# One more tile of each softmax row sum added by GpSimd instead of TensorE, in three attentions

## The chip, the cores and the metric

The kernel runs on one core of a Trainium2 chip. Five engines work in parallel, each through its own list of instructions, and wait for each other only by counters (semaphores): TensorE (PE, matmuls; PEld is its weight load), VectorE (DVE), ScalarE (ACT), GpSimd (POOL) and SyncE (SP, which issues transfers). The metric is the device time of one execution in microseconds (us); before the change the median of 3 runs is 1062.59 us, from 1061.31 to 1064.09.

## The reference, cut to what matters

An image of 32 x 32 positions and 384 channels goes through four layers, each added to its input after a group norm: an attention with pooled queries, keys and values and relative positions (layer 0), a mixture of four experts (layer 1), an attention with relative positions (layer 2) and a plain attention (layer 3). All three attentions have 12 heads of 32 channels over 1024 positions, and what the change touches is the softmax:

```
# layers 0 and 2
attn = einsum('bqc,bkc->bqk', qf * scale, kf)
attn = attn.reshape(B*nh, H, W, H, W) + rel_h[:, :, :, :, None] + rel_w[:, :, :, None, :]
attn = softmax(attn.reshape(B*nh, H*W, H*W), axis=-1)
o = attn @ vf
# layer 3
attn = softmax(einsum('bhnd,bhmd->bhnm', q, k) * scale, axis=-1)
out = einsum('bhnm,bhmd->bhnd', attn, v)
```

The softmax divides the exponentials of a row by their sum over all 1024 keys. The change is in who adds up that sum.

## The kernel before, in words

**Blocks and tiles.** An attention runs over 6 blocks (`BLOCKS`): 3 groups of four heads, times 2 halves of 512 queries. A block runs over 8 key tiles of 128 keys (`KT`), t = 0 to 7. For a tile TensorE computes the scores of the four heads into PSUM banks 0 to 3 (`scores`, one matmul per head in layer 3, two in the relative layers 0 and 2), keys on the partitions. ScalarE turns them into exponentials, two heads at a time (`weights`, L1114 to 1125), and TensorE multiplies these with the values and adds up over the tiles in bank 4 (`weigh`, L789). Between the scores TensorE also computes a second copy of the next block's scores, queries on the partitions (`max_tile`); VectorE takes their maxima (L1314), which go back into the scores as one more row of the queries, so that the exponentials don't overflow.

**Where the exponentials lie.** Tile 0 of a block has a buffer of its own (`first_slots`, alternating by block). Tiles 1 to 7 go through a ring (`ring_slots`, L164) of 3 buffers in layer 0, 4 in layer 2 and 5 in layer 3. Before ScalarE writes a ring buffer again it waits until GpSimd has added the tile that lay there (L1121 to 1123), if that was one of the added tiles.

**The row sums.** A block's sum over the keys is made in two parts. GpSimd adds tiles 1 to `ADDED[l]` into tile 0, one 128 x 2048 add each (L497 to 505); each waits for its tile's exponentials and for the add before it. TensorE then sums over the partitions with a matrix of ones into bank 5 (`total`, L802): first the tiles that GpSimd doesn't add, then tile 0, which holds the added ones. In blocks 0 to 4 `ADDED` is 6, 6 and 5 (layers 0, 2, 3), in the last block `ADDED_LAST` is 4, 4 and 3.

**The order on TensorE** is written out by hand. `between(b, t)` (L827) stands in the middle of tile t's scores: at t = 0 it weighs tile 7 of the block before and calls `total` for that block's tiles above `ADDED`; at t = 2 it calls `total` for that block's tile 0, which waits for `added`, GpSimd's count. TensorE works in order, so everything behind that call waits too. In the last block the calls of t = 0 stand ahead of the tile, and its own tiles above `ADDED_LAST` are summed one by one.

**After the sums.** ScalarE copies bank 5 out (L1138), SP moves one row per head into a small tile, VectorE inverts it (`invert_small`, L1411), SP brings it back and spreads it over the partitions (L420 to 424). VectorE multiplies each block's output with it (L1439) and, in layer 0 alone, adds the queries (`add_queries`, L1419). It does so for blocks 0 to 4 one after the other, once the maxima of the last block are done, with `invert_small(4)` ahead of block 4's multiplication. `output` (L885) on TensorE starts when these five are done (`o_ready`); the last block's sums are inverted directly (L1443).

Of the kernel before, what the change touches and what calls it, by code (L numbers as in the profile page):

```python
# [46 lines left out]
KT = TOK // P  # L47
# [8 lines left out]
TAPS = 9  # L56
PE_TAPS = 2

ADDED = {0: 6, 2: 6, 3: 5}
ADDED_LAST = {0: 4, 2: 4, 3: 3}  # L60
MAX_TILES = GH * QT * NHALF
EARLY = 6
# [15 lines left out]
def build(nc, x_in, params_in, wqkv_in, wproj_in, vbias_in, rel_in, fc1_in, fc2_in, fc2b_in,  # L78
          router_in, ident_in, ident16_in, center_in, average_in, same_group_in, onehot_in,
          expert_in, out):  # L80
    with ExitStack() as ctx:
# [117 lines left out]
        def ring_at(b, t):  # L199

            return (KT - 1) * b + t - 1

        def prob(l, b, t):

            return first_slots[b % 2] if t == 0 else ring_slots[l][ring_at(b, t) % len(ring_slots[l])]
# [7 lines left out]
        def inverses_count(l, b):  # L213

            return (BLOCKS - 1) * NTH[l] + b

        def added(l, b):

            return ADDED_LAST[l] if b == BLOCKS - 1 else ADDED[l]

# [267 lines left out]
        def _(pool):  # L488
# [5 lines left out]
            def attention(l):  # L494

                lay = L[l]
                for b in range(BLOCKS):  # L497
                    for t in range(1, added(l, b) + 1):
# [3 lines left out]
                        else:  # L502
                            pool.wait_ge(lay["added"], ADDED[l] * b + t - 1)
                        nc.gpsimd.tensor_tensor(prob(l, b, 0), prob(l, b, 0), prob(l, b, t), ALU.add)\  # L504
# [37 lines left out]
        def _(pe):  # L542
            def mm(o, lhs, rhs, start, stop):
                return nc.tensor.matmul(o, lhs, rhs, start=start, stop=stop, skip_group_check=True)  # L544
# [118 lines left out]
            def low_group_ready(l, g):  # L663

                if l == 0:
                    n = CH + g
                    for i in range(2):
                        pe.wait_ge(L[0][f"low_placed{i}"], 16 * LOW_PLACES * ((n + 2 - i) // 2))

            def max_tile(l, b, n):  # L670

                lay = L[l]
                j, tq, h = n // (NHALF * QT), n // NHALF % QT, n % NHALF
                if MAX_TILES * b + n >= 2:
                    pe.wait_ge(lay["max_read"], MAX_TILES * b + n - 1)
                if l == 0 and b and b % NHALF == 0 and n == 0:
                    group_ready(0, b // NHALF)
                mm(banks[:, bank_of_maximum(l, b, n), :], qa[0:3 * HD, b, j, chunk(tq)],
                   ka[0:3 * HD, b // NHALF, j, half(h)], True, True).then_inc(lay["max_full"], 1)

            def max_rows(l, b):

                pe.wait_ge(L[l]["negmax_ready"], b + 1)
                if b >= 2:
                    pe.wait_ge(sums_read, inverses_count(l, b - 1))
                for j in range(GH):
                    for tq in range(QT):
                        at = j * QT + tq
                        last = mm(banks[HD * j:HD * j + HD, 5, chunk(tq)],
                                  negmax[:, at:at + 1].to_broadcast([P, HD]), ident16[:, :], True, True)  # L690
                last.then_inc(L[l]["rows_full"], 1)
# [72 lines left out]
            def attention(l):  # L764
# [13 lines left out]
                def scores(b, t, j):  # L778
                    if j % 2 == 0 and 2 * KT * b + 2 * t >= 2:
                        pe.wait_ge(lay["probs_ready"], 2 * KT * b + 2 * t - 1 + j // 2)  # L780
                    last = mm(banks[:, j, :], ka[0:3 * HD + 1, b // NHALF, j, chunk(t)],
                              qa[0:3 * HD + 1, b, j, :], True, not rel)
                    if rel:
                        last = mm(banks[:, j, :], kb[:, b // NHALF, j, chunk(t)],
                                  qb[:, b, j, :], False, True)
                    if j % 2:
                        last.then_inc(lay["scores_ready"], 1)

                def weigh(b, t):  # L789

                    pe.wait_ge(lay["probs_ready"], 2 * KT * b + 2 * t + 2)
                    if t == 0 and b >= 1:
                        pe.wait_ge(lay["o_raw"], b)
                    for j in range(GH):
                        last = mm(banks[HD * j:HD * j + HD, 4, :], values[:, b // NHALF, t, HD * j:HD * j + HD],
                                  prob(l, b, t)[:, j, :], t == 0, t == KT - 1)
                    if t == 0:
                        last.then_inc(lay["first_used"], 1)
                    elif t == KT - 1:
                        last.then_inc(lay["out_full"], 1)  # L800

                def total(b, t, start, stop):  # L802

                    if start and b < BLOCKS - 1:
                        pe.wait_ge(lay["rows_read"], b + 2)
                    elif start:
                        pe.wait_ge(sums_read, inverses_count(l, b))
                    if stop:
                        pe.wait_ge(lay["added"], ADDED[l] * b + added(l, b))
                    for j in range(GH):  # L810
                        last = mm(banks[HD * j:HD * j + HD, 5, :], ones[:, :], prob(l, b, t)[:, j, :], start, stop)
                    if stop:
                        last.then_inc(sums_full, 1)

                def maxima(b, t):

                    if t == KT - 1:
                        return [(b + 2, n) for n in range(EARLY)] if b + 2 < BLOCKS else []
                    at = EARLY + sum(MAX_AT[:t])
                    return [(b + 1, n) for n in range(at, at + MAX_AT[t])] if b + 1 < BLOCKS else []  # L820
# [6 lines left out]
                def between(b, t):  # L827

                    if t >= 1:
                        weigh(b, t - 1)  # L830
                        if b == BLOCKS - 1 and t - 1 > added(l, b):
                            total(b, t - 1, t - 2 == added(l, b), False)
                    elif b >= 1:
                        weigh(b - 1, KT - 1)
                        for u in range(ADDED[l] + 1, KT):
                            total(b - 1, u, u == ADDED[l] + 1, False)
                    if t == 2 and 1 <= b < BLOCKS - 1:
                        total(b - 1, 0, False, True)

                max_rows(l, 0)  # L840
                for n in range(EARLY):
# [6 lines left out]
                for b in range(BLOCKS):  # L848
                    for t in range(KT):
                        if t == KT - 1 and b + 1 < BLOCKS:  # L850
                            max_rows(l, b + 1)
                        if t == 0 and (b == BLOCKS - 1 or not rel):
                            between(b, t)
                        if t == 0:
                            pe.wait_ge(lay["rows_placed"], 16 * b + 16)
                        if t == 0 and b % NHALF == 0:
                            low_group_ready(l, b // NHALF)
                        tiles = maxima(b, t)
                        before, after, middle = SPREAD[rel][len(tiles)]
                        taken = iter(tiles)  # L860

                        def take(count):

                            for m in itertools.islice(taken, count):
                                max_tile(l, *m)

                        take(before)
                        for j in range(GH):
                            if j == 2 and b < BLOCKS - 1 and not (t == 0 and not rel):
                                between(b, t)  # L870
                                take(middle)
                            elif j == 2 and b < BLOCKS - 1:
                                take(middle)
                            elif j == 2 and t == 2:
                                total(b - 1, 0, False, True)
                            scores(b, t, j)
                            take(after[j])
                        if b == BLOCKS - 1 and t > 0:
                            between(b, t)
# [71 lines left out]
            norm(0)  # L951
            pooled_qkv()
            attention(0)
            output(0)
            norm(1)
            experts()
            norm(2)
            plain_qkv(2)
            attention(2)
            output(2)  # L960
            norm(3)
            plain_qkv(3)
            attention(3)
            output(3)


        @block.scalar
        def _(act):
# [135 lines left out]
            def attention(l):  # L1104
# [9 lines left out]
                def weights(b, t, p):  # L1114
# [6 lines left out]
                    before = ring_at(b, t) - len(ring_slots[l])  # L1121
                    if p == 0 and t >= 1 and before >= 0 and before % (KT - 1) + 1 <= ADDED[l]:
                        act.wait_ge(lay["added"], ADDED[l] * (before // (KT - 1)) + before % (KT - 1) + 1)
# [489 lines left out]
```

## Time and profile before

| | |
|---|---|
| median of 3 runs | 1062.59 us (1061.31 to 1064.09) |
| the profiled execution's own time | 1065.27 us |
| its span, first to last instruction | 1063.5 us |
| TensorE matmul busy | 942.2 us, 89% of the span |
| VectorE busy | 676.3 us, 64% |
| ScalarE busy | 441.7 us, 42% |
| GpSimd busy | 486.4 us, 46%, 192 instructions |
| mean granted TensorE clock | 0.929 of full speed |

The three attentions stand at about 205 to 394 us, 599 to 785 us and 873 to 1044 us of the span. In a row of the timeline the first number is the start in us from the span's start, the second the duration, then engine, source line, operation, what it writes and reads, and how many instructions the row merges (x8); in brackets the idle time ahead of it and what ended that. A set of four matmuls of `weigh` or `total` shows as x8 (an f32 matmul is two instructions), with `values` or `ones` as its second operand. A window row names a stretch, then the busy time of PE, PEld, DVE, ACT and POOL (number of instructions), then the granted TensorE clock (1.00 is 2.4 GHz, 0.50 is 1.2 GHz), the transfers' share and GB/s.

### The profile page before, as it was taken

To read this page: it belongs to the slowest core of one execution; us is meant where nothing else is said; L and a number is where in the kernel's file an instruction comes from. 1 tells how busy PE (TensorE), PEld (TensorE's weight loads), DVE (VectorE), ACT (ScalarE), POOL (GpSimd) and SP (SyncE) were. 2 spreads that over 40 slices of the span, in tenths; PEclk is the share of its full clock that TensorE was granted. 3 is DMA by queue.
4 is the path that set the end of the run, shared out by engine and by line. 5 is a ranking of instruction groups with operands and counts; after the bars stand their busy time and mean duration, and the time that the engine had idled before them with its cause. 6 is when DMAs were issued, how large, how long until landed. Compare 5 with 4: busy or idle time off the path is not lost.

```text
span 1063.5 us, 12003 instructions
## 1 busy us (share of the span) xinstructions
PE 942.2 (89%) x4806; PEld 359.8 (34%) x4806; DVE 676.3 (64%) x989; ACT 441.7 (42%) x493; POOL 486.4 (46%) x192
## 2 busy tenths in 40 slices
PE   3999864899999987997867899999997889999988
PEld 2445431233333224633533333333234332222223
DVE  5996654766666864226446776666637796766653
ACT  2463441155555540122220255555642115655571
POOL 0010011098888960000230289888930308777781
PEclk9999995599999998778987899999997989999999
DMA  4030457100000004000393000000020510000001
GB/s 168 1 76 13 60 76 172 43 1 12 4 9 11 12 11 151 1 0 0 90 134 74 8 1 11 12 4 9 14 76 25 148 29 1 11 8 6 11 18 64
DMA packets 33172, 41.84 MB, mean 39 GB/s; under 512 B 9601, under 2 KB 24273, under 8 KB 33117
## 3 DMA queue, kind: packets, MB, share of 16 engines
q1 hardware_dynamic: 29788, 33.21, 12.7%
q0 software_dynamic: 3328, 7.87, 4.0%
q8 instruction: 38, 0.62, 0.2%
q14 instruction: 18, 0.14, 0.0%
HBM read 14.79 MB, written 1.57 MB: 15 GB/s over the span
## 4 chain that ended last, share of the span: by engine, by line
PE 74%; DVE 16%; DMA 4%; ACT 3%; SPq 2%; issue 2%; DVEq 0%; ACTq 0%
PE banks L544 73%; DVE negmax_half L1314 6%; DVE xn_o L1419 2%; DMA kb<-in_onehot 1%; DVE xn_o L1439 1%; DVE probs L1288 1%; DMA ka<-stage 1%; SPq L348 1%; ACT probs L1124 1%; DVE values L1373 1%; DMA qa<-rinv 1%; DVE stats L1456 1%; DVE xn_o L1218 1%; DVE x L1462 0%; DVE stage L1339 0%
## 5 line engine op out<-in xcount | busy, mean ns | idle before, releaser
L1314 DVE TENSOR_REDUCE negmax_half<-banks 128x1 f32<-128x512 f32 x576 | 374.3, 686 | 178.0 <-PE banks L544 175.7
L504 POOL TENSOR_TENSOR probs<-probs,arena 128x2048 f32<-128x2048 f32 x52 | 236.9, 4555 | 121.0 <-ACT arena L1124 114.6
L544 PE MATMUL banks<-ka,qa 96*128 96x512 f16 x576 | 232.7, 407 | 48.6 <-DVE negmax_half L1314 15.6
L544 PE MATMUL banks<-qa,ka 97*128 97x512 f16 x576 | 213.0, 388 | 2.8 <-ACT probs L1124 2.7
L1124 ACT ACTIVATE arena<-banks 128x1024 f32<-128x1024 f32 x136 | 137.7, 1023 | 96.2 <-PE banks L544 94.1
L544 PE MATMUL banks<-qb,kb 128*128 128x512 f16 x384 | 147.3, 384 | 0.0
L504 POOL TENSOR_TENSOR probs<-probs,stage 128x2048 f32<-128x2048 f32 x26 | 118.9, 4572 | 18.7 <-ACT stage L1124 15.2
L544 PEld LDWEIGHTS banks<-ka,qa 96*128 96x128 f16 x576 | 56.1, 99 | 202.4 <-DVE negmax_half L1314 135.4
L544 PE MATMUL banks<-xn_o,arena 128*128 128x512 f16 x378 | 93.2, 404 | 14.7 <-DVE xn_o L1218 13.9
L544 PEld LDWEIGHTS banks<-qa,ka 97*128 97x128 f16 x576 | 55.2, 98 | 134.4 <-ACT arena L1124 34.4
L1124 ACT ACTIVATE stage<-banks 128x1024 f32<-128x1024 f32 x64 | 65.1, 1023 | 43.1 <-PE banks L544 40.1
L544 PE MATMUL banks<-arena,values 128*32 128x512 f32 x544 | 72.4, 604 | 2.7 <-ACT arena L1124 2.7
L504 POOL TENSOR_TENSOR probs<-probs,qfull 128x2048 f32<-128x2048 f32 x13 | 58.9, 4530 | 13.0 <-ACT qfull L1124 11.6
L348 POOL DMA_DIRECT2D qb<-qfull x12 | 6.4, 536 | 125.1 <-DVE qfull L1339 125.1
L1124 ACT ACTIVATE probs<-banks 128x1024 f32<-128x1024 f32 x36 | 36.9, 1024 | 57.2 <-PE banks L544 57.2
L544 PEld LDWEIGHTS banks<-xn_o,arena 128*128 128x128 f16 x378 | 38.5, 103 | 65.2 <-DVE xn_o L1218 14.9
L1439 DVE TENSOR_TENSOR xn_o<-xn_o,qa 128x512 f32<-128x512 f32 x15 | 39.6, 2671 | 26.3 <-DMA qa<-rinv 26.3
L544 PEld LDWEIGHTS banks<-qb,kb 128*128 128x128 f16 x384 | 38.0, 99 | 35.7 <-issue 1.4
L544 PE MATMUL banks<-xn_o,wproj 128*128 128x512 f32 x108 | 47.1, 595 | 1.2 <-DVE xn_o L1419 1.2
L1124 ACT ACTIVATE qfull<-banks 128x1024 f32<-128x1024 f32 x36 | 36.6, 1023 | 21.3 <-PE banks L544 21.3
L348 POOL DMA_DIRECT2D qb<-kb x12 | 7.2, 604 | 73.7 <-DVE kb L1257 73.7
L1288 DVE SCALAR_TENSOR_TENSOR probs<-ka,params,probs 128x1024 f32<-128x1024 f32 x30 | 38.5, 1282 | 0.8
(173 smaller groups left out, 1050.3 us busy)
## 6 DMA issues: line engine op xcount, KB each, us to landing
qa<-rinv SPq DMA_DIRECT2D x15, 256.0 KB
probs<-in_wqkv SPq DMA_DIRECT2D x6, 576.0 KB, 5.8
ka<-stage SPq DMA_DIRECT2D x48, 64.0 KB, 2.5
qa<-in_wqkv SPq DMA_DIRECT2D x3, 576.0 KB, 8.3
wproj<-in_wproj SPq DMA_DIRECT2D x3, 576.0 KB, 3.9
ka<-in_onehot SPq DMA_DIRECT2D x12, 130.0 KB
x<-in_x SPq DMA_DIRECT2D x3, 512.0 KB, 4.8
qa<-ka SPq DMA_DIRECT2D x8, 192.0 KB, 5.6
```

The source lines that it names most:

```text
L348: queue.dma_start(to, own).then_inc(L[l][("placed", "low_placed")[a] + str(n % 2)], 16)
L504: nc.gpsimd.tensor_tensor(prob(l, b, 0), prob(l, b, 0), prob(l, b, t), ALU.add)\
L544: return nc.tensor.matmul(o, lhs, rhs, start=start, stop=stop, skip_group_check=True)
L1124: nc.scalar.activation(prob(l, b, t)[:, 2 * p:2 * p + 2, :], banks[:, 2 * p:2 * p + 2, :], ACT.Exp).then_inc(lay["probs_ready"], 1)
L1218: nc.vector.tensor_tensor(xn16[:, 1, a, half(c)], xfull[:, a, half(c)], xn16[:, 0, a, half(c)], ALU.subtract).then_inc(xn_lo, 1)
L1288: ins = nc.vector.scalar_tensor_tensor(acc, src, w, acc, ALU.mult, ALU.add)
L1314: nc.vector.tensor_reduce(negmax_half[:, n // 2, n % 2:n % 2 + 1], banks[:, bank_of_maximum(l, b, n), :], AX.X, ALU.max, negate=True).then ...
L1373: nc.vector.scalar_tensor_tensor(values[:, :, k, :], banks[:, n % 6, 0:C].rearrange("p (g n) -> p g n", g=CH), 1 / WUP, vbias[:, :].rearra ...
L1419: nc.vector.tensor_tensor(o[:, b, :], o[:, b, :], q[:, b, :], ALU.add).then_inc(lay["o_ready"], 1)
L1439: nc.vector.tensor_tensor(o[:, b, :], o[:, b, :], inverse_rows(b), ALU.mult).then_inc(scaled, 1)
L1456: return nc.vector.bn_stats(stats[:, n % CH, n // CH, :], x[:, n % CH, half(n // CH)])
```

## The change

GpSimd adds one tile more per block in blocks 0 to 4: all seven ring tiles in layers 0 and 2, six in layer 3. TensorE sums one tile less for each of these blocks. In layers 0 and 2 no tile is left for `total` at t = 0, so the call for tile 0 at t = 2 both opens and closes the accumulation in bank 5. The last block's numbers (`ADDED_LAST`) stay.

```diff
-ADDED = {0: 6, 2: 6, 3: 5}
+ADDED = {0: 7, 2: 7, 3: 6}
 ADDED_LAST = {0: 4, 2: 4, 3: 3}
...
                         for u in range(ADDED[l] + 1, KT):
                             total(b - 1, u, u == ADDED[l] + 1, False)
                     if t == 2 and 1 <= b < BLOCKS - 1:
-                        total(b - 1, 0, False, True)
+                        total(b - 1, 0, ADDED[l] == KT - 1, True)
...
                             elif j == 2 and t == 2:
-                                total(b - 1, 0, False, True)
+                                total(b - 1, 0, ADDED[l] == KT - 1, True)
```

TensorE, layer 0, tile 0 of block 1: the difference between before (-) and now (+). `arena` is a ring buffer, here with tile 7 of block 0; `ones` stands for `total`, `values` for `weigh`.

```order
@@ -355,6 +355,4 @@
 L544 MATMUL banks<-arena,values 32x512 [waits l0_probs_ready]
 L544 MATMUL banks<-arena,values 32x512 x3
-L544 MATMUL banks<-arena,ones 32x512 [waits l0_rows_read]
-L544 MATMUL banks<-arena,ones 32x512 x3
 L544 MATMUL banks<-qa,ka 128x512 [waits l0_probs_ready]
 L544 MATMUL banks<-qb,kb 128x512
```

The four matmuls of tile 7's `total` are gone; the scores follow tile 7's `weigh` directly.

TensorE, layer 0, tile 2 of block 1, where tile 0's buffer (`probs`) is summed:

```order
@@ -385,5 +383,5 @@
 L544 MATMUL banks<-arena,values 32x512 [waits l0_probs_ready]
 L544 MATMUL banks<-arena,values 32x512 x3
-L544 MATMUL banks<-probs,ones 32x512 [waits l0_added]
+L544 MATMUL banks<-probs,ones 32x512 [waits l0_added,l0_rows_read]
 L544 MATMUL banks<-probs,ones 32x512 x3
 L544 MATMUL banks<-qa,ka 128x512 [waits l0_probs_ready]
```

The call stands where it stood; it takes over the wait for bank 5 (`rows_read`), and its wait for `added` now counts seven adds.

GpSimd, layer 0, from the fourth add of block 0 on; `stage` and `arena` are ring buffers, and the wait for `first_used` marks the first add of a block:

```order
 L504 TENSOR_TENSOR probs<-probs,arena 128x2048 [waits l0_added,l0_probs_ready] x2
 L504 TENSOR_TENSOR probs<-probs,stage 128x2048 [waits l0_added,l0_probs_ready]
+L504 TENSOR_TENSOR probs<-probs,arena 128x2048 [waits l0_added,l0_probs_ready]
 L504 TENSOR_TENSOR probs<-probs,arena 128x2048 [waits l0_first_used,l0_probs_ready]
 L504 TENSOR_TENSOR probs<-probs,stage 128x2048 [waits l0_added,l0_probs_ready]
 L504 TENSOR_TENSOR probs<-probs,arena 128x2048 [waits l0_added,l0_probs_ready] x2
 L504 TENSOR_TENSOR probs<-probs,stage 128x2048 [waits l0_added,l0_probs_ready]
-L504 TENSOR_TENSOR probs<-probs,arena 128x2048 [waits l0_added,l0_probs_ready]
+L504 TENSOR_TENSOR probs<-probs,arena 128x2048 [waits l0_added,l0_probs_ready] x2
 L504 TENSOR_TENSOR probs<-probs,stage 128x2048 [waits l0_first_used,l0_probs_ready]
```

A seventh add stands ahead of the first add of the next block.

## Rows read from the trace of the kernel before

**Rows 1.** The page: busy us, share of the span, instructions of each engine.
```profile
PE 942.2 (89%) x4806; PEld 359.8 (34%) x4806; DVE 676.3 (64%) x989; ACT 441.7 (42%) x493; POOL 486.4 (46%) x192
```

**Rows 2.** The page: the chain that ended last, by engine.
```profile
PE 74%; DVE 16%; DMA 4%; ACT 3%; SPq 2%; issue 2%; DVEq 0%; ACTq 0%
```

**Rows 3.** Timeline of GpSimd, layer 0, blocks 0 to 2 (columns above).
```profile
212.51 9.20 POOL L504 TENSOR_TENSOR probs<-probs,arena 128x2048 f32<-128x2048 f32 x2 [25.65 <-ACT arena L1124]
...
235.85 4.54 POOL L504 TENSOR_TENSOR probs<-probs,stage 128x2048 f32<-128x2048 f32 x1
243.59 4.54 POOL L504 TENSOR_TENSOR probs<-probs,arena 128x2048 f32<-128x2048 f32 x1 [3.20 <-ACT arena L1124]
...
275.53 4.54 POOL L504 TENSOR_TENSOR probs<-probs,stage 128x2048 f32<-128x2048 f32 x1 [3.69 <-ACT stage L1124]
```

**Rows 4.** Timeline of TensorE, layer 0, block 1, around both calls of total.
```profile
235.61 1.06 PE L544 MATMUL banks<-arena,values 128*32 128x512 f32 x8
236.50 1.04 PE L544 MATMUL banks<-arena,ones 128*32 128x512 f32 x8
237.47 0.39 PE L544 MATMUL banks<-qa,ka 97*128 97x512 f16 x1
...
244.79 1.04 PE L544 MATMUL banks<-probs,ones 128*32 128x512 f32 x8
```

**Rows 5.** Timeline of ScalarE, layer 0: second exponential of block 1's tile 2.
```profile
247.07 1.02 ACT L1124 ACTIVATE stage<-banks 128x1024 f32<-128x1024 f32 x1 [0.57 <-PE banks L544]
```

**Rows 6.** Timeline of GpSimd, layer 0, last block.
```profile
374.26 9.74 POOL L504 TENSOR_TENSOR probs<-probs,arena 128x2048 f32<-128x2048 f32 x2
384.15 4.80 POOL L504 TENSOR_TENSOR probs<-probs,stage 128x2048 f32<-128x2048 f32 x1
```

**Rows 7.** Timeline of ScalarE, layer 0, the last tile's exponentials.
```profile
389.04 1.94 ACT L1124 ACTIVATE stage<-banks 128x1024 f32<-128x1024 f32 x2 [3.01 <-POOL probs L504]
```

**Rows 8.** Timeline of VectorE, end of layer 0.
```profile
356.40 2.11 DVE L1439 TENSOR_TENSOR xn_o<-xn_o,qa 128x512 f32<-128x512 f32 x1
358.55 4.91 DVE L1419 TENSOR_TENSOR xn_o<-xn_o,qfull 128x512 f32<-128x512 f32 x1
...
384.47 0.24 DVE L1414 RECIPROCAL row_inverses<-row_sums 128x16 f32<-128x16 f32 x1
393.49 0.69 DVE L1439 TENSOR_TENSOR xn_o<-xn_o,qa 128x512 f32<-128x512 f32 x1 [8.78 <-DMA qa<-rinv]
```

**Rows 9.** Timeline of TensorE, layer 0, last block and output.
```profile
370.31 1.06 PE L544 MATMUL banks<-probs,ones 128*32 128x512 f32 x8
...
395.06 15.69 PE L544 MATMUL banks<-xn_o,wproj 128*128 128x512 f32 x36 [1.24 <-DVE xn_o L1419]
```

**Rows 10.** Layer 2: timelines of GpSimd, VectorE and TensorE.
```profile
605.90 9.21 POOL L504 TENSOR_TENSOR probs<-probs,arena 128x2048 f32<-128x2048 f32 x2 [31.67 <-ACT arena L1124]
749.79 12.57 DVE L1439 TENSOR_TENSOR xn_o<-xn_o,qa 128x512 f32<-128x512 f32 x4
763.70 1.06 PE L544 MATMUL banks<-probs,ones 128*32 128x512 f32 x8
785.19 15.72 PE L544 MATMUL banks<-xn_o,wproj 128*128 128x512 f32 x36
```

**Rows 11.** Layer 3: timelines of GpSimd (block 4) and TensorE (last block).
```profile
999.94 4.54 POOL L504 TENSOR_TENSOR probs<-probs,qfull 128x2048 f32<-128x2048 f32 x1 [6.62 <-ACT qfull L1124]
1026.74 1.06 PE L544 MATMUL banks<-probs,ones 128*32 128x512 f32 x8
1044.49 3.70 PE L544 MATMUL banks<-xn_o,wproj 128*128 128x512 f32 x8
```

**Rows 12.** Windows of 1 us ahead of layer 3, around a pause of TensorE.
```profile
832.00:833.00 1.00, 0.80 (x4) 0.19 (x2) 1.00 (x1) 0.00 (x0) 0.00 (x0) 1.00 0.50 125
835.00:836.00 1.00, 0.08 (x1) 0.12 (x2) 0.00 (x0) 0.09 (x1) 0.63 (x2) 0.76 0.70 196
...
839.00:840.00 1.00, 1.00 (x7) 0.41 (x5) 0.69 (x2) 0.00 (x0) 0.00 (x0) 1.00 0.49 119
```

## The prediction

> **What bounds the kernel now.** I read the shares of the engines first, then the chain of waits, then the timelines of GpSimd, TensorE, ScalarE and VectorE through the three attentions, and last the granted clock around TensorE's pauses. By the shares TensorE bounds the kernel (942.2 us busy, 89%) and GpSimd is idle more than half of the time (486.4 us, 46%) [rows 1]; the chain that ended last says the same, 74% TensorE [rows 2]. Moving work from the one to the other looks free. But GpSimd's 46% is an average over stages in which it does nothing, and the change loads it in the attentions alone.
>
> There the picture is another. In layer 0 GpSimd starts at 212.51, and six adds follow each other without a pause; five of them take from 212.51 to 235.85, so 4.67 us each, 4.54 of it the add and 0.13 the step to the next [rows 3]. It waits only at the start of a block: 3.20 us ahead of block 1's first add at 243.59, 3.69 ahead of block 2's at 275.53 [rows 3]. So a block takes 275.53 - 243.59 = 31.94 us, of which GpSimd works 6 x 4.67 = 28.0. The room left is 3.9 us, and the change asks for another 4.67.
>
> **What TensorE gains.** The removed call starts at 236.50, 0.89 after the weigh ahead of it, and the scores behind it start 0.97 later [rows 4]; I take 0.89. There are 5 blocks in 3 layers, 15 calls, 13.4 us together. With nothing else in the way a block of layers 0 and 2 would take 31.94 - 0.89 = 31.05.
>
> **What GpSimd costs in layers 0 and 2.** Seven adds take 7 x 4.67 = 32.7 us, more than the 31.05 that TensorE needs and more than the 31.94 before. TensorE meets GpSimd at tile 2 of the next block, where tile 0's total waits for the last add. In block 1 that call starts at 244.79 [rows 4], now at 243.9 for TensorE; the seventh add of block 0 ends at 212.51 + 7 x 4.67 - 0.13 = 245.1. TensorE stands for 1.2 us, and everything queued behind the call stands with it: the scores, the maxima, and so VectorE and ScalarE. From there a block takes 32.7 us, if GpSimd never waits. It doesn't: when the call is released, tile 1's exponentials have been weighed already, and tile 2's are done 247.07 + 1.02 - 244.79 = 3.3 us after the call's start [rows 4, 5], within the 4.67 of the first add. The adds are a chain, each waiting for the one before, so they end at 212.51 + 4.67 n.
>
> The Trainium skill (GPSIMD Engine Reference, section Performance versus the Vector engine) gives 4497 ns for this very add; by that alone, without the step of 0.13 between two adds, a block would take 31.5 us, layers 0 and 2 would come out about even and the whole some 5 us faster. The rows decide for 4.67, since the adds of a backlog are spaced so.
>
> **The end of layer 0** is what costs most. GpSimd has 5 x 7 + 4 = 39 adds. Before, its last one ends at 384.15 + 4.80 = 388.95 [rows 6], and the last tile's exponentials wait 3.01 us for it, as the ring of three buffers is full [rows 7]: this end is GpSimd's already. At the same time VectorE scales the outputs. Its operation of 128 x 512 with both inputs in SBUF takes 0.69 us when GpSimd has finished, and 4.91 when it adds [rows 8]; GpSimd's add beside it takes 4.80 to 4.87 instead of 4.54, and two of them 9.89 from start to start, 4.95 each [rows 6]. So one VectorE operation passes per add. Before, the pauses of GpSimd let some slip through.
>
> The Trainium skill (SBUF, section on the shared port pair) says why: a VectorE operation with two SBUF inputs and a GpSimd one that reads SBUF take turns, whoever starts first holds the pair to its end. The trace agrees (4.91 against 0.69). Without the rule layer 0 would lose only GpSimd's own delay, the first rival below.
>
> Now step by step. The call of block 4 stood at 244.79 + 3 x 31.94 = 340.6; now the 28th add ends at 212.51 + 28 x 4.67 - 0.13 = 343.1, 2.5 later. So the first scaling comes at 356.40 + 2.5 = 358.9, in the 32nd add, which ends at 361.9. From there GpSimd has no pause to its last add, and VectorE's next seven operations (a scaling and an addition of the queries for each of blocks 0 to 3, less the first) take one add each: the 39th add ends at 361.9 + 7 x 4.95 = 396.5, the eighth operation at 396.9. Queued behind it on VectorE is the small inversion of block 4's sums, at 384.47 before [rows 8]. It moves by 12.4 us, and with it SP's two transfers, for which VectorE waits 8.78 us [rows 8], block 4's scaling, and the output matmuls at 395.06 that wait for it [rows 9]. They start at 407.5: **+12.4 us**. TensorE's own work ended at 395.06 - 1.24 = 393.8 [rows 9], 4.9 after the last add; now at 401.4. It stands for 6 us.
>
> **The end of layer 2** has one VectorE operation per block and no addition of queries, so the inversion is not late. Here block 4's sum decides: its total starts at 763.70 [rows 10]; now the 35th add ends at 605.90 + 35 x 4.67 = 769.3, plus 3 x 0.28 for the scalings that start 2.5 after 749.79 [rows 10] and collide with the last adds: 770.1. **+6.4 us**, and the rest of the block follows at TensorE's pace to the output at 785.19 [rows 10], now 791.6; the four adds of the last block end at 789 and are not late.
>
> **Layer 3** has six adds, 28.0 us, and GpSimd waits 6.62 us per block before [rows 11], enough for another 4.67 and for TensorE's gain. So it gains 0.89 per block, until block 4: its first add moves from 999.94 to 996.4, its sixth ends at 996.4 + 6 x 4.67 + 0.6 for two collisions = 1025.0. TensorE would be at this block's total at 1026.74 - 5 x 0.89 = 1022.3, waits, and passes at 1025.0 instead of 1026.74 [rows 11]. **-1.7 us**, which the output at 1044.49 [rows 11] keeps.
>
> **The clock.** After a pause of some 3 us from 832.8 on, TensorE's granted clock fell from 1.00 to 0.50 near 835.5 and was back at 839 [rows 12]: 3.5 us at half speed, 1.75 us lost. Two new pauses are as long or longer: the 6 us ahead of layer 0's output, and the wait for the 35th add in layer 2 (TensorE is there at 763.70 + 2.5 - 0.89 = 765.3, so 4.8 us). The same wait in layer 0 (the total of block 4 passes at 361.9 + 3 x 4.95 = 376.7 instead of 370.31, [rows 9]) is hidden, since GpSimd paces that block. I take **+3.3 us** for both, with bounds of 0 (no fall) and 8 (each a twice longer return). The pauses of 1.2 to 1.6 us in the blocks I count at nothing; the same length ahead of layer 0's output (1.24, [rows 9]) left its matmuls at 15.69 / 36 = 0.44 us each, full speed. Their bound is the third rival.
>
> **The sum** is +12.4 + 6.4 - 1.7 + 3.3 = +20.4 us. The profiled execution took 1065.27 us (span 1063.5, 1.8 around it), 2.7 above the median of 1062.59, so it would become 1085.7, and the median 1083.
>
> **Rivals.**
> 1. GpSimd's chain without VectorE's: if the scalings in layer 0 find gaps between the adds, only the last add counts there, 396.5 - 388.95 = +7.5 or less; without collisions 212.51 + 39 x 4.67 - 388.95 = +5.6. Then the sum is about +11, 1074. Against it stand four operations of 4.9 us in this very stretch, one of them in [rows 8].
> 2. GpSimd keeps up, not slower: if seven adds fit into 31.05 us, that is from 4.44 us per add down, TensorE never waits and keeps the 13.4 us: 1049. For it speaks only that profiles of GpSimd are rough; against it that the spacing in the backlog is no span of one instruction but the difference of starts.
> 3. The pauses of TensorE in every block bring the clock down: with 7 us at half speed behind each, twice the return of [rows 12], 3.5 us are lost, of which GpSimd's pace covers 32.7 - 31.05 = 1.65; 1.9 in each of 8 blocks is +15, so 1098. For it: falls after pauses near 3 us [rows 12]; against it the pause of 1.24 without one.
> 4. No change, as gains and losses cancel: it would need GpSimd's adds at about 4.5 us.
>
> **How the numbers follow.** The forecast has a chance of 0.71, its own range 1077 to 1089 (clock 0 to 8 less what is doubtful at the ends of layers). Rival 1 has 0.12, rival 2 0.06, rival 3 0.07, rival 4 0.04. The range of 1072 to 1091 holds the forecast and rival 1 and leaves out the others, 0.17. Within 0.3% (3.2 us) a measurement of this kernel can't tell from no change: faster 0.06, same 0.04, slower 0.90.
>
> **What would show it.** GpSimd in layers 0 and 2: adds back to back, 4.67 apart, from the first to the 39th, with no idle time ahead of a block's first add. TensorE: an idle time that GpSimd ends, at tile 2 of each block, about 1.2 us in block 1, 1.6 in the next ones, near 5 in the last. VectorE at the end of layer 0: eight operations of 4.9 us in a row and the inversion 12 us later. Layer 3: blocks of 28.9 instead of 29.8 us. The prediction is wrong if blocks of layer 0 take under 32 us, if the scalings pass quickly between the adds, or if half-speed stretches appear inside the blocks.

## The result and the profile after

The changed kernel takes 1085.24 us in the median of 4 runs (1082.86 to 1086.56); the kernel before, beside it, 1063.07 (1061.31 to 1064.09). The ratio is 1.0197 with an interval of 1.0178 to 1.0216: slower by 22 us, where +20.4 had been forecast. The profiled execution took 1086.56 us, its span is 1084.8, 21.3 longer than that of before.

The page of after: busy us, share of the span and instructions of each engine, and the chain that ended last by engine.

```profile
PE 939.8 (87%) x4686; PEld 357.5 (33%) x4686; DVE 698.9 (64%) x989; ACT 442.1 (41%) x493; POOL 555.8 (51%) x207
...
PE 43%; POOL 29%; DVE 16%; DMA 4%; SPq 3%; ACT 2%; issue 2%; POOLq 0%; DVEq 0%; ACTq 0%
```

Against [rows 1], TensorE has lost 120 instructions (15 calls of eight) and GpSimd has gained 15. Against [rows 2], the chain has changed: GpSimd had no share listed in it and now holds 29%, at only 51% busy.

The timeline of GpSimd in layer 0, from the first add into block 1 and at the last add (start us, duration, engine, line, operation, what is written and read, count; in brackets the idle time ahead and what ended it):

```profile
213.13 9.20 POOL L504 TENSOR_TENSOR probs<-probs,arena 128x2048 f32<-128x2048 f32 x2 [25.65 <-ACT arena L1124]
...
241.15 9.00 POOL L504 TENSOR_TENSOR probs<-probs,arena 128x2048 f32<-128x2048 f32 x2
250.29 4.52 POOL L504 TENSOR_TENSOR probs<-probs,stage 128x2048 f32<-128x2048 f32 x1
255.31 9.19 POOL L504 TENSOR_TENSOR probs<-probs,arena 128x2048 f32<-128x2048 f32 x2 [0.50 <-POOL probs L504]
...
391.71 4.81 POOL L504 TENSOR_TENSOR probs<-probs,stage 128x2048 f32<-128x2048 f32 x1
```

The pauses of 3.20 and 3.69 us at the start of a block in [rows 3] are gone. In this stretch one pause is left, 0.50 us, and the row names GpSimd's own last add as what ended it; the kernel before has it too, also ahead of its tenth add (0.49 us, at 257.98). The row at 241.15 holds the seventh and the eighth add, the eighth being the first of block 1, with nothing between them.

TensorE's waits of after, grouped by what ended them (us in total, times, longest), and its timeline at the calls of `total` and at the outputs of layers 0, 2 and 3:

```profile
PE banks L544 <- POOL probs L504: 21.1, 11, 4.3
```

```profile
245.82 1.06 PE L544 MATMUL banks<-probs,ones 128*32 128x512 f32 x8 [1.08 <-POOL probs L504]
278.66 1.07 PE L544 MATMUL banks<-probs,ones 128*32 128x512 f32 x8 [1.55 <-POOL probs L504]
376.89 1.94 PE L544 MATMUL banks<-probs,ones 128*32 128x512 f32 x8 [4.33 <-POOL probs L504]
407.56 18.33 PE L544 MATMUL banks<-xn_o,wproj 128*128 128x512 f32 x36 [6.18 <-DVE xn_o L1419]
785.93 1.94 PE L544 MATMUL banks<-probs,ones 128*32 128x512 f32 x8 [4.34 <-POOL probs L504]
810.12 15.72 PE L544 MATMUL banks<-xn_o,wproj 128*128 128x512 f32 x36
1046.45 1.06 PE L544 MATMUL banks<-probs,ones 128*32 128x512 f32 x8 [2.46 <-POOL probs L504]
```

Five waits each in layers 0 and 2 and one in layer 3 make the eleven. The output of layer 0 starts at 407.56, against 395.06 in [rows 9], after 6.18 us of standing still, and its 36 matmuls take 18.33 us instead of 15.69.

VectorE at the end of layer 0, the rows that answer to [rows 8]:

```profile
359.45 3.08 DVE L1439 TENSOR_TENSOR xn_o<-xn_o,qa 128x512 f32<-128x512 f32 x1
362.56 4.89 DVE L1419 TENSOR_TENSOR xn_o<-xn_o,qfull 128x512 f32<-128x512 f32 x1
367.38 5.01 DVE L1439 TENSOR_TENSOR xn_o<-xn_o,qa 128x512 f32<-128x512 f32 x1
...
392.15 4.92 DVE L1419 TENSOR_TENSOR xn_o<-xn_o,qfull 128x512 f32<-128x512 f32 x1
396.99 0.24 DVE L1414 RECIPROCAL row_inverses<-row_sums 128x16 f32<-128x16 f32 x1
406.00 0.69 DVE L1439 TENSOR_TENSOR xn_o<-xn_o,qa 128x512 f32<-128x512 f32 x1 [8.77 <-DMA qa<-rinv]
```

Eight operations, the first of 3.08 us and seven of 4.9 to 5.0, stand one behind the other, each beside one GpSimd add; the inversion comes at 396.99, and the first operation after GpSimd's last add takes 0.69.

Where the time went, by differences of starts. "Layer" runs from its first GpSimd add to the start of its output matmuls, "output" is the duration of those, "gap" runs from their end to the next attention's first add; starts and tails of the runs differ by less than 2.7 us. All in us, from one profiled execution each; the runs in the lower rows are those of the next section.

| kernel | layer 0 | output | gap | layer 2 | output | gap | layer 3 | span |
|---|---|---|---|---|---|---|---|---|
| before | 182.55 | 15.69 | 195.15 | 179.29 | 15.72 | 80.55 | 163.03 | 1063.5 |
| after | 194.43 | 18.33 | 196.30 | 187.93 | 15.72 | 77.08 | 162.86 | 1084.8 |
| layer 0 alone | 194.44 | 18.31 | 196.35 | 179.29 | 15.72 | 75.59 | 163.04 | 1074.6 |
| layer 2 alone | 182.56 | 15.69 | 195.25 | 187.27 | 15.72 | 80.25 | 164.63 | 1073.1 |
| layer 3 alone | 182.55 | 15.69 | 196.34 | 179.29 | 15.72 | 79.20 | 162.84 | 1062.5 |
| inversion early | 188.23 | 15.72 | 191.95 | 187.29 | 15.72 | 79.00 | 161.27 | 1069.8 |
| narrow adds | 174.98 | 15.72 | 197.67 | 174.99 | 15.72 | 77.57 | 158.74 | 1047.6 |
| counts by block | 182.53 | 15.69 | 192.02 | 179.28 | 15.72 | 78.60 | 161.14 | 1058.3 |
| both | 180.15 | 15.72 | 194.45 | 179.29 | 15.72 | 80.04 | 159.60 | 1057.8 |
| six and seven | 179.65 | 15.72 | 194.73 | 178.76 | 15.72 | 77.51 | 159.60 | 1052.6 |

Of the 21.3 us, layer 0 has 11.88, its output 2.64, layer 2 has 8.64, layer 3 has -0.17: 23.0 in the three attentions. The rest, -1.7, lies outside them. The gaps spread over 192.0 to 197.7 and 75.6 to 80.6 us from run to run, in kernels whose code there is the same. At the extremes the granted clock over a gap goes with its length: 0.83 in the gap of 191.95 us and 0.80 in that of 197.67, 0.86 in 75.59 and 0.83 in 80.55; what sets the clock there stays open. So a difference of a few us between two kernels is read here from the layers' columns first.

### The profile page after: what moved, and what is told of

Same layout as the page of the kernel before. It is cut to its first block, busy times and chain, and to the rows that moved or that the text cites. A ratio compares the mean times of both kernels' runs of the same rounds, so it can differ in the third digit from the quotient of the medians.

```text
span 1084.8 us, 11818 instructions
## 1 busy us (share of the span) xinstructions
PE 939.8 (87%) x4686; PEld 357.5 (33%) x4686; DVE 698.9 (64%) x989; ACT 442.1 (41%) x493; POOL 555.8 (51%) x207
## 4 chain that ended last, share of the span: by engine, by line
PE 43%; POOL 29%; DVE 16%; DMA 4%; SPq 3%; ACT 2%; issue 2%; POOLq 0%; DVEq 0%; ACTq 0%
PE banks L544 43%; POOL probs L504 29%; DVE negmax_half L1314 6%; DVE xn_o L1419 2%; SPq L348 2%; DVE xn_o L1439 2%; DMA ka<-stage 1%; DMA kb<-in_onehot 1%; DVE probs L1288 1%; DVE values L1373 1%; DMA qa<-rinv 1%; DMA x<-in_x 1%; DVE stats L1456 1%; DVE xn_o L1218 1%; DVE x L1462 0%
## 5 line engine op out<-in xcount | busy, mean ns | idle before, releaser
L504 POOL TENSOR_TENSOR probs<-probs,arena 128x2048 f32<-128x2048 f32 x60 | 273.4, 4560 | 95.3 <-ACT arena L1124 87.5
L544 PE MATMUL banks<-qa,ka 97*128 97x512 f16 x576 | 215.2, 391 | 2.7 <-ACT probs L1124 2.7
L504 POOL TENSOR_TENSOR probs<-probs,stage 128x2048 f32<-128x2048 f32 x30 | 137.6, 4587 | 4.3 <-POOL probs L504 0.4
L1439 DVE TENSOR_TENSOR xn_o<-xn_o,qa 128x512 f32<-128x512 f32 x15 | 58.1, 3902 | 26.3 <-DMA qa<-rinv 26.3
L504 POOL TENSOR_TENSOR probs<-probs,qfull 128x2048 f32<-128x2048 f32 x15 | 68.6, 4574 | 2.8 <-ACT qfull L1124 1.1
L544 PE MATMUL banks<-xn_o,wproj 128*128 128x512 f32 x108 | 49.8, 622 | 6.2 <-DVE xn_o L1419 6.2
L348 POOL DMA_DIRECT2D kb<-stage x24 | 11.9, 502 | 56.2 <-DVE stage L1339 25.5
## 6 DMA issues: line engine op xcount, KB each, us to landing
qa<-ka SPq DMA_DIRECT2D x8, 192.0 KB, 5.5
```

What stands on the lines that cost most here:

```text
L348: queue.dma_start(to, own).then_inc(L[l][("placed", "low_placed")[a] + str(n % 2)], 16)
L1439: nc.vector.tensor_tensor(o[:, b, :], o[:, b, :], inverse_rows(b), ALU.mult).then_inc(scaled, 1)
```

## The experiments

The theory is the prediction's: in layers 0 and 2 GpSimd's seven adds are longer than a block, and in layer 0 the operations of VectorE that stand behind them delay the small inversion. Against it stand two accounts: that every added GpSimd instruction costs the same, wherever it is (15 instructions, 22 us), and that at the end of layer 0 GpSimd's last add decides and not VectorE's queue.

**One layer at a time.** Three kernels make the change in one layer only.

```diff
-ADDED = {0: 7, 2: 7, 3: 6}
+ADDED = {0: 7, 2: 6, 3: 5}
```

> The change in layer 0 alone (7, 6, 5 adds). My theory (GpSimd's pace, then VectorE's chain of scalings that delays the inversion, then a fall of the clock ahead of the output): +11.9 us to the output's start and +2.2 us in the output, so +14 us on the kernel before, 1077. Rival, a general contention in which each of the 15 new adds costs the same (22 us / 15): 5 adds cost +7.4, 1070.

```diff
-ADDED = {0: 7, 2: 7, 3: 6}
+ADDED = {0: 6, 2: 7, 3: 5}
```

> The change in layer 2 alone (6, 7, 5 adds). My theory (TensorE waits for the 35th add, then runs at half clock for some 6 us): +6.4 and some 2 us more, 1071 to 1072. Equal cost per add: +7.4, 1070. A cost in layer 0 alone, spread by the clock: +0.

```diff
-ADDED = {0: 7, 2: 7, 3: 6}
+ADDED = {0: 6, 2: 6, 3: 6}
```

> The change in layer 3 alone (6, 6, 6 adds). My theory: four blocks gain 0.89 us each, block 4 waits for its sixth add, so -1.7 us at block 4's total, of which a fall of the clock behind that wait takes back some 1.6: between 1061 and 1063, no change that can be measured. Equal cost per add: +7.4, 1070.

Measured beside 1063.41 us of the kernel before: layer 0 alone 1076.68, ratio 1.0123 (1.0108 to 1.0138); layer 2 alone 1072.4, 1.0070 (1.0049 to 1.0092); layer 3 alone 1062.21, 0.9987 (0.9974 to 1.0000). That is +13.3, +9.0 and -1.2, together +21.1 of the 22. The intervals are 1.4 to 2.3 us wide to either side; within that the parts add up, so no large effect comes from the layers acting on each other. An equal price per instruction falls: the same five adds cost 13 us in one layer, 9 in another and nothing in the third. The table says the same without the scatter of the gaps: with layer 0 alone, layer 0 is 194.44 against 194.43 in after, and the other layers of that run are as before. With layer 2 alone, layer 2 is 7.98 longer than before.

One column of that run stands out: layer 3, whose code is that of the kernel before, takes 164.63 us instead of 163.03. The granted clock fell in its last block, behind two pauses of TensorE of 0.68 and 0.80 us. The second pause and a window of this kernel (columns as in [rows 12]):

```profile
1032.68 0.61 PE L544 MATMUL banks<-qa,ka 97*128 97x512 f16 x2 [0.80 <-ACT probs L1124]
```

```profile
1034.00:1037.00 3.00, 3.00 (x14) 0.33 (x10) 0.00 (x0) 1.48 (x2) 2.14 (x1) 0.50 0.00 0
```

The kernel before has the same two pauses there, and its granted clock stays at 1.00 over the five us behind them. So the clock can fall in layer 3 without the change in it, and that costs 1.6 us.

**The small inversion one place earlier.** In layer 0 it is put ahead of block 3's scaling instead of block 4's; the adds stay.

```diff
-                    if b == last - 1:
-                        invert_small(b)
+                    if b == last - (2 if l == 0 else 1):
+                        invert_small(last - 1)
```

> The changed kernel, but VectorE in layer 0 inverts block 4's sums ahead of block 3's scaling instead of behind it and its addition of the queries. My theory (the inversion is late because one VectorE operation passes per add): the output starts when TensorE is free, 6.2 us earlier, with no pause and no fall of the clock, 2.2 us more: -8.4 us on the changed kernel, 1077. Rival, that the last add alone sets layer 0's end: no change, 1085.

Measured: 1077.2 us, ratio 1.0115 (1.0086 to 1.0144), 8 less than after. VectorE's and TensorE's timelines of this kernel at the end of layer 0:

```profile
385.66 0.24 DVE L1414 RECIPROCAL row_inverses<-row_sums 128x16 f32<-128x16 f32 x1
...
395.56 0.68 DVE L1439 TENSOR_TENSOR xn_o<-xn_o,qa 128x512 f32<-128x512 f32 x1
...
399.88 15.72 PE L544 MATMUL banks<-xn_o,wproj 128*128 128x512 f32 x36
```

GpSimd's last add of layer 0 in this kernel, whose first starts at 211.65:

```profile
390.28 4.81 POOL L504 TENSOR_TENSOR probs<-probs,stage 128x2048 f32<-128x2048 f32 x1
```

The transfers of the inverted sums now run beside the two slow operations that remain, block 4's scaling doesn't wait for them, the output starts with no idle time ahead of it, and its matmuls are back at 15.72 us. Layer 0 is 6.20 shorter than in after and its output 2.61: 8.8 us by moving one small operation, with all 39 adds left in place. That the queue on VectorE decided the end of layer 0 is thereby shown, and that the last add alone decides (1085) falls. What is left of layer 0's loss is 188.23 - 182.55 = 5.7 us. The last add ends 395.09 - 211.65 = 183.4 us after the first one's start, where it was 388.95 - 212.51 = 176.4 before: the chain of adds is 7.0 later, collisions with VectorE included, for which the first rival had +7.5 or less. TensorE no longer stands the 1.24 us of [rows 9] ahead of the output, which leaves the 5.7. That this lies near the same rival's +5.6, worked out without collisions, is chance. (The profiled execution is the shortest of its four, by 5 us; its gap ahead of layer 2 and its layer 3 are short too, in code that the edit leaves as it is.)

**Narrow adds.** All seven adds stay, but each takes three quarters of the columns, so the sums are incomplete; everything else is as in after.

```diff
-nc.gpsimd.tensor_tensor(prob(l, b, 0), prob(l, b, 0), prob(l, b, t), ALU.add)
+nc.gpsimd.tensor_tensor(prob(l, b, 0)[:, 0:3, :], prob(l, b, 0)[:, 0:3, :], prob(l, b, t)[:, 0:3, :], ALU.add)
```

> The changed kernel with adds of three heads instead of four (128 x 1536; the fourth head's tiles 1 to 7 are left out of the sums), so that seven adds take about 7 x 3.55 = 25 us, less than TensorE's 31.05 per block. My theory (the loss is GpSimd's pace, and TensorE's gain of 0.89 us per call is there underneath): TensorE never waits for an add in the relative layers, blocks of 31.1 us, all three outputs 4 to 4.5 us earlier than in the kernel before: 1049 to 1051. Rival, that the new order of TensorE or more GpSimd instructions cost by themselves: 1063 or more.

Measured beside 1064.64 of before: 1046.73 us, ratio 0.9838 (0.9822 to 0.9855). GpSimd's and VectorE's timelines of this kernel at the end of layer 0:

```profile
352.42 3.44 POOL L504 TENSOR_TENSOR probs<-probs,stage 128x1536 f32<-128x1536 f32 x1 [0.28 <-ACT stage L1124]
```

```profile
356.45 3.82 DVE L1419 TENSOR_TENSOR xn_o<-xn_o,qfull 128x512 f32<-128x512 f32 x1
360.19 3.92 DVE L1439 TENSOR_TENSOR xn_o<-xn_o,qa 128x512 f32<-128x512 f32 x1
364.14 0.69 DVE L1419 TENSOR_TENSOR xn_o<-xn_o,qfull 128x512 f32<-128x512 f32 x1
```

With adds of 3.44 us TensorE has no wait for GpSimd left, and layers 2 and 3 are 4.3 us shorter than before, close to the 5 x 0.89 = 4.5 that the prediction gave to the removed calls. So the change's gain exists, and it was the length of the adds that ate it; the rival, that the new order of TensorE or more instructions cost by themselves (1063 or more), falls. Layer 0 gains more, 7.57, which is mainly why the whole came out below the expectation: the last tiles' exponentials don't wait for the ring either ([rows 7] had 3.01 us there). VectorE's operation beside an add takes 3.82 and 3.92 us instead of 4.9, and 0.69 where GpSimd has a gap: its length follows that of the add beside it.

**Layer 3 by blocks.** Layers 0 and 2 as in the kernel before; layer 3 adds six tiles in blocks 0 to 3, five in block 4 so that its total isn't late, and three in the last. The counts are read per block; waits that used `ADDED[l] * b` use the sum of the blocks ahead.

```diff
-ADDED = {0: 7, 2: 7, 3: 6}
-ADDED_LAST = {0: 4, 2: 4, 3: 3}
+ADDED = {0: (6,) * 5 + (4,), 2: (6,) * 5 + (4,), 3: (6, 6, 6, 6, 5, 3)}
```

> The kernel before in layers 0 and 2; in layer 3 six adds in blocks 0 to 3, five in block 4, three in the last. My theory (block 4's sixth add is the one that comes too late, and the clock falls behind that wait): four gains of 0.86 to 0.89 us stay, -3.5 us on the kernel before, 1059 to 1060. Rival, that layer 3 has no gain to give, as with its change alone: 1062 to 1063.

Measured: 1059.62 us, ratio 0.9949 (0.9933 to 0.9964). Two block starts on GpSimd's timeline of this kernel, one of the kernel before that comes ahead of the last in [rows 11], and two windows of this kernel's last block (busy us of PE, PEld, DVE, ACT and POOL, granted clock, transfers' share, GB/s):

```profile
935.26 4.54 POOL L507 TENSOR_TENSOR probs<-probs,qb 128x2048 f32<-128x2048 f32 x1 [1.08 <-ACT qb L1127]
...
964.24 4.54 POOL L507 TENSOR_TENSOR probs<-probs,arena 128x2048 f32<-128x2048 f32 x1 [1.08 <-ACT arena L1127]
```

```profile
970.11 4.54 POOL L504 TENSOR_TENSOR probs<-probs,arena 128x2048 f32<-128x2048 f32 x1 [6.62 <-ACT arena L1124]
```

```profile
1013.00:1018.00 5.00, 3.52 (x27) 0.86 (x20) 5.00 (x3) 2.53 (x4) 3.73 (x1) 1.00 0.00 0
1018.00:1023.00 5.00, 5.00 (x22) 0.71 (x22) 0.48 (x1) 3.10 (x4) 2.25 (x1) 0.66 0.00 0
```

A block takes 964.24 - 935.26 = 28.98 us. Before it was 999.94 - 970.11 = 29.83: GpSimd's wait there fell from 6.62 ([rows 11]) to 1.08, and it still waits, so TensorE sets the pace and keeps the gain. In this execution 1.5 of it went again in the last block, where the clock fell. No total is late there; the pauses of TensorE just ahead of the fall are 0.68 and 0.80 us, as with layer 2 alone. The same code in the next two kernels has the same two pauses and no fall, and kept it all, 163.03 - 159.60 = 3.43. The whole fell by 5.0 in the medians, more than the 3.5 expected; layer 3 gives at most 3.43 of that, and in the profiled execution the gap ahead of layer 2 is 3.1 shorter.

**Both, without the seventh adds.** The previous kernel with the early inversion of layer 0, and one add fewer in layer 0's last block, whose exponentials waited for it.

```diff
-ADDED = {0: (6,) * 5 + (4,), 2: (6,) * 5 + (4,), 3: (6, 6, 6, 6, 5, 3)}
+ADDED = {0: (6,) * 5 + (3,), 2: (6,) * 5 + (4,), 3: (6, 6, 6, 6, 5, 3)}
...
-                    if b == last - 1:
-                        invert_small(b)
+                    if b == last - (2 if l == 0 else 1):
+                        invert_small(last - 1)
```

> Layer 3 as in l3_blocks; in layer 0 six adds per block, three in the last, and VectorE inverts block 4's sums ahead of block 3's scaling. My theory: in layer 0 the output starts when TensorE is done, at about 392.3 instead of 395.1 (-2.8), as the last tile's exponentials no longer wait for an add; with layer 3's -3.5 that is -6.3 us, 1057. Rival, that TensorE's additional total (0.89) takes the gain of layer 0 back: 1059 to 1060.

Measured: 1059.15 us, ratio 0.9948 (0.9934 to 0.9962). ScalarE's and TensorE's timelines at the end of layer 0:

```profile
388.83 1.94 ACT L1127 ACTIVATE stage<-banks 128x1024 f32<-128x1024 f32 x2 [1.42 <-PE banks L547]
```

```profile
394.02 15.72 PE L547 MATMUL banks<-xn_o,wproj 128*128 128x512 f32 x36
```

The last exponentials wait 1.42 us for TensorE instead of 3.01 for GpSimd, and layer 0 is 2.40 shorter than before, where 2.8 had been expected. Two things were changed in layer 0, and no run separates them. The whole, 1059.15, lies in the rival's range and not at the 1057 of the theory: in the whole time the difference from the previous kernel, half a microsecond, can't be told, and only layer 0's own column speaks against the rival.

**Six and seven in turns.** Two of layer 0's and two of layer 2's blocks get seven adds, the blocks around them six, so that two blocks, 31.94 + 31.05 = 63.0 us by the prediction's numbers, hold 13 adds, 60.7 us.

```diff
-ADDED = {0: (6,) * 5 + (3,), 2: (6,) * 5 + (4,), 3: (6, 6, 6, 6, 5, 3)}
+ADDED = {0: (6, 7, 6, 7, 6, 3), 2: (6, 7, 6, 7, 6, 4), 3: (6, 6, 6, 6, 5, 3)}
```

> The kernel best with seven adds in blocks 1 and 3 of layers 0 and 2, six in the others. My theory (GpSimd has 3.9 us of room in a block, an add takes 4.67, and the removed total gives 0.89): TensorE waits 0.3 us in such a block and gains 0.55, as the pause before the next block takes up the rest: 4 x 0.55, -2.2 us on best. Rival, that every seventh add makes TensorE wait as in the change: +1 us per such block, +4 on best.

Measured: 1057.12 us, ratio 0.9929 (0.9909 to 0.9948), faster than the kernels before and after the change. TensorE's waits for GpSimd in this kernel, and the first of them with the weigh ahead of it:

```profile
PE banks L547 <- POOL probs L507: 1.6, 4, 0.6
```

```profile
274.45 1.06 PE L547 MATMUL banks<-stage,values 128*32 128x512 f32 x8
276.10 1.07 PE L547 MATMUL banks<-probs,ones 128*32 128x512 f32 x8 [0.59 <-POOL probs L507]
```

Layer 0 is 0.50 shorter than in the previous kernel and layer 2 0.53, half of the 1.1 each that was expected. Four waits, 1.6 us of standing still together, are left at the blocks that follow, where 0.3 each had been expected; the one shown costs more than it stands still, as the total starts 1.65 us behind the weigh instead of 0.89, 0.76 late. The rival, a loss, is refuted by these columns. That it is faster than the previous kernel in the whole time, by 2.0 in the medians, isn't shown: the intervals overlap.

## Why the prediction was right, and where it was not

**The pace of the adds** held. In after the first add starts at 213.13 and the seventh at 241.15, six steps of 4.67 us. In layer 0 TensorE waited 1.08 us in block 1 (1.2 forecast), 1.55, 1.19 and 1.20 in the next three (1.6) and 4.33 in the last (5).

The Trainium skill (GPSIMD Engine Reference, section Performance versus the Vector engine) has 4497 ns for such an add. The trace is near that for a single add, 4.52 to 4.54 us; the chain advances by 4.67 from start to start, and it is this number that gave the time.

**The end of layer 0** held in mechanism and nearly in size. From the first add to the inversion it was 384.47 - 212.51 = 171.96 before and is 396.99 - 213.13 = 183.86: +11.9, where +12.4 was forecast; some pairs of adds took 9.00 us from start to end instead of 9.20, which brought the chain ahead of the first scaling forward. That the delay of the inversion, and not that of the last add, set the output is what the early inversion shows.

The Trainium skill (SBUF — State Buffer, section SBUF: two separate sides) says of a VectorE operation with two SBUF inputs and a GpSimd one that reads SBUF, which share a pair of ports, that whichever starts first holds the pair for its whole length. The runs agree: the VectorE operation takes 4.9 us beside adds that take 4.54 alone, 3.8 to 3.9 beside adds of 3.44, 0.69 beside none.

**The end of layer 2**: from the first add to block 4's total it was 763.70 - 605.90 = 157.80 [rows 10] and is 785.93 - 622.19 = 163.74, so +5.9 (6.4 forecast).

**The clock** was the term that was too small. The output of layer 0 took 18.33 - 15.69 = 2.64 more, and from block 4's total to the output layer 2 took 24.19 instead of 21.49, 2.70 more: together 5.3 us, where I had taken 3.3 with bounds of 0 and 8. Windows of after around the pause ahead of layer 0's output, and one behind the wait in layer 2:

```profile
405.00:406.00 1.00, 0.00 (x0) 0.00 (x0) 0.00 (x0) 0.00 (x0) 0.00 (x0) 1.00 0.12 27
406.00:407.00 1.00, 0.00 (x0) 0.00 (x0) 0.96 (x2) 0.00 (x0) 0.00 (x0) 0.53 0.00 0
...
412.00:413.00 1.00, 1.00 (x3) 0.48 (x2) 0.14 (x1) 0.00 (x0) 0.00 (x0) 0.56 0.00 0
413.00:414.00 1.00, 1.00 (x4) 0.43 (x3) 0.75 (x1) 0.00 (x0) 0.00 (x0) 1.00 0.50 34
...
786.00:787.00 1.00, 1.00 (x8) 0.13 (x8) 0.33 (x1) 0.00 (x0) 1.00 (x1) 0.50 0.00 0
```

The granted clock is at half, 1.2 GHz, from about 406 to 412.5. Of these 6.5 us TensorE stood still in the first 1.5; the other 5 at half speed lose 2.5, nearly all of the 2.64. In layer 2 it is at half from about 785 to 791.6. In [rows 12] 3.5 us at half speed had cost 1.75; the return took longer here. In the executions of all ten kernels the clock falls in layers 0 and 2 only at the waits of 4.3 us and at the pause of 6.2 us ahead of layer 0's output, and not at that output where the early inversion took the pause away.

**Layer 3** is the step that missed. A block takes 988.99 - 960.02 = 28.97 us, as forecast (28.9), and block 4's total did come earlier by what was forecast: it stood 1026.74 - 881.46 = 145.28 us after the first add [rows 11] and stands 1046.45 - 902.92 = 143.53 after it now, -1.75 against -1.7. The first adds, of before and of after:

```profile
881.46 9.20 POOL L504 TENSOR_TENSOR probs<-probs,arena 128x2048 f32<-128x2048 f32 x2 [28.50 <-ACT arena L1124]
```

```profile
902.92 9.20 POOL L504 TENSOR_TENSOR probs<-probs,arena 128x2048 f32<-128x2048 f32 x2 [28.14 <-ACT arena L1124]
```

But the words "which the output keeps" were wrong in this execution: layer 3 as a whole gained 0.17. The prediction had the wait ahead of this total, 1025.0 - 1022.3 = 2.7 us, and passed over it in its term for the clock, without a reason. Here it is 2.46 us, and after it the clock fell:

```profile
1048.00:1049.00 1.00, 1.00 (x6) 0.20 (x8) 1.00 (x1) 0.93 (x2) 1.00 (x1) 0.50 0.00 0
...
1051.00:1052.00 1.00, 1.00 (x9) 0.16 (x8) 1.00 (x2) 0.92 (x1) 0.57 (x2) 0.91 0.00 0
```

With layer 3 alone the same 2.46 us were followed by a fall too, with the early inversion 2.45 us were not, and there layer 3 gained 163.03 - 161.27 = 1.76. But the same fall, at the same cost, stands in two executions without that pause, layer 2 alone and counts by block, behind pauses of 0.68 and 0.80 us which every kernel here has. Of the ten executions, two of the three with the late total fell and two of the seven without it. So that the late total brought the clock down isn't shown, and the cause stays open. What the sum lacked is a term for the clock in layer 3's last block, between 0 and 1.6 us by the run; the ten runs of layer 3 alone, with -1.2 us and an interval of -2.8 to 0, can't tell how often it is paid.

The errors partly cancel: in the attentions +23.0 was measured and +20.4 forecast, and the gaps gave back some 2 us in this execution. That the whole came within 2 us of the forecast is in this part luck.

**The rivals.** The chain without VectorE's queue (1074) is refuted for the change as it is; with the early inversion, which takes that queue away, the time comes near it (1077.2). GpSimd keeping up (1049) would have needed shorter adds, and with the narrow ones the kernel does take 1046.73. A falling clock in every block (1098) is refuted by two windows of after, from the first add of layers 0 and 2 to their long waits: the granted clock, in the third column from the end, is 1.00 over both, with the short pauses inside, and GpSimd is busy for 154.21 of 159 us.

```profile
213.00:372.00 159.00, 152.26 (x898) 49.78 (x897) 110.44 (x158) 89.45 (x95) 154.21 (x35) 1.00 0.04 8
622.00:784.00 162.00, 152.88 (x899) 49.84 (x897) 113.53 (x159) 90.45 (x96) 157.21 (x35) 1.00 0.04 8
```

Only after the two waits of 4.3 us does a set of `total` take 1.94 instead of 1.06. In layer 0 GpSimd's pace covers that, as forecast. Half-speed stretches inside blocks, one of the signs of being wrong, do appear in the last blocks of the three attentions: the one in layer 2 was forecast, the one in layer 0 costs nothing there, as the last exponentials wait 2.71 us for GpSimd all the same, and the one in layer 3 is the miss above. That nothing changes is refuted by the time.

## What to carry to other kernels

An engine that is busy for 46% of a kernel can be full in the stage that matters: before giving it work, compare its pace from start to start with one period of that stage, here 6 x 4.67 = 28.0 in 31.9 us, and ask for the room left rather than for the share. Then look at what it shares with others: here each VectorE operation with two SBUF inputs had to take one whole add of GpSimd, so a small operation queued behind eight of them came 12 us late, and putting it one place earlier returned 8.8 us. And where the room differs by stage, let the count differ too: with counts by block, and in the last kernels the early inversion and one add fewer in layer 0's last block, the loss of 22 us became a gain of 5 to 7.5 (before 1064.64; 1059.62 to 1057.12).

## What was not expected of the hardware

In layer 3's last block the granted clock fell to half in four of ten executions and stayed at 1.00 in the others, and the pauses just ahead don't tell the two groups apart: a pause of 2.45 to 2.46 us at the same call was followed by a fall twice and once not, and pauses of 0.68 and 0.80 us, which all ten have, were followed by one twice without it. And GpSimd's chain is not quite regular: some pairs of adds took 9.00 instead of 9.20 us, and ahead of the tenth add of layer 0 a pause of 0.49 to 0.50 us followed on its own add in all kernels with full adds, the one before too. Neither has been explained.
